# Two-layer attention and mixture-of-experts kernel: in local units 0 to 5, the next unit's maxima and shift end four steps ahead instead of three

**Profiler page.** The page is one execution under the profiler, slowest core; times in us unless marked ns, Lnnn a source line. Parts: engine busy times, 40 slices in busy tenths (PEclk is TensorE's granted clock), DMA queues, the critical chain, the costliest instruction groups (busy, mean ns, idle before and its releaser), DMA issues.

```text
span 734.1 us, 20439 instructions
## 1 busy us (share of the span) xinstructions
PE 615.2 (84%) x7679; PEld 377.7 (51%) x7679; DVE 564.4 (77%) x1265; ACT 463.6 (63%) x774; POOL 421.0 (57%) x646
## 2 busy tenths in 40 slices
PE   3567999989988879898989888898968999999960
PEld 1333445444544434344434444444423999999960
DVE  2565688788778898989898989888864778766665
ACT  3035676676676656777767776766776667566534
POOL 5016576667666462424645555566685766765763
PEclk9569999999999999999999999999999999999995
DMA  6746646645725427262635445351122233332655
GB/s 204 185 109 129 163 109 138 167 125 118 181 74 126 142 49 183 50 178 46 180 71 160 91 146 105 123 129 54 26 62 62 63 85 79 95 95 74 129 111 171
DMA packets 59004, 84.31 MB, mean 115 GB/s; under 512 B 7848, under 2 KB 48272, under 8 KB 55836
## 3 DMA queue, kind: packets, MB, share of 16 engines
q1 hardware_dynamic: 52284, 68.78, 37.1%
q0 software_dynamic: 6336, 13.71, 7.9%
q10 hardware_dynamic: 288, 0.52, 0.2%
HBM read 43.55 MB, written 37.17 MB: 110 GB/s over the span
## 4 chain that ended last, share of the span: by engine, by line
PE 46%; DVE 15%; DMA 11%; issue 9%; ACT 9%; POOL 5%; SPq 3%; POOLq 0%; DVEq 0%; ACTq 0%
PE side_ps L1502 9%; PE pair_ps L1651 8%; PE pair_ps L1663 8%; DMA arena<-parts_dram 6%; ACT probs L762 5%; PE pair_ps L1425 4%; PE pair_ps L1523 4%; DVE row_max L938 4%; POOL rows_dram L672 2%; DMA rows_dram<-rows,row_at 2%; SPq L489 2%; ACT parts L801 2%; DMA arena<-shift_t 2%; DVE row_max L940 2%; PE pair_ps L1482 2%
## 5 line engine op out<-in xcount | busy, mean ns | idle before, releaser
L762 ACT ACTIVATE probs<-pair_ps 128x1024 f32<-128x1024 f32 x272 | 275.9, 1022 | 123.2 <-PE pair_ps L1425 121.5
L1502 PE MATMUL side_ps<-probs,v_aug 128*32 128x256 f32 (+3 forms) x2048 | 159.7, 407 | 9.3 <-POOL probs L660 4.0
L647 POOL TENSOR_SCALAR_AFFINE_SELECT probs<-probs 128x512 f32<-128x512 f32 x96 | 61.3, 639 | 110.3 <-ACT probs L762 109.4
L1425 PE MATMUL pair_ps<-arena 50*128 50x256 bf16 (+3 forms) x1024 | 106.6, 284 | 19.8 <-DMA arena<-shift_t 6.7
L889 ACT ACTIVATE arena<-pair_ps,arena 128x128 f32<-128x128 f32 x284 | 81.1, 369 | 56.4 <-PE pair_ps L1651 54.8
L929 DVE TENSOR_REDUCE row_max<-pair_ps 128x4 f32<-128x768 f32 x96 | 88.9, 949 | 27.7 <-PE pair_ps L1459 27.2
L713 POOL DMA_INDIRECT outputs_dram<-arena x71 | 71.6, 1009 | 45.1 <-DVE arena L1293 32.1
L1425 PEld LDWEIGHTS pair_ps<-arena 50*128 50x128 bf16 x1024 | 32.1, 94 | 98.7 <-issue 40.9
L938 DVE TENSOR_REDUCE row_max<-pair_ps 128x2 f32<-128x1024 f32 x64 | 76.6, 1218 | 7.7 <-PE pair_ps L1482 7.4
L1502 PEld LDWEIGHTS side_ps<-probs,v_aug 128*32 128x32 f32 x2048 | 47.7, 109 | 62.5 <-issue 36.6
L940 DVE TENSOR_REDUCE row_max<-pair_ps 128x8 f32<-128x1024 f32 x64 | 77.4, 1218 | 2.7 <-PE pair_ps L1482 2.7
(11 more groups left out here) (178 smaller groups left out, 998.3 us busy)
## 6 DMA issues: line engine op xcount, KB each, us to landing
arena<-parts_dram SPq DMA_DIRECT2D x96, 192.0 KB
parts_dram<-parts SPq DMA_DIRECT2D x32, 384.0 KB
parts_dram<-parts SPq DMA_DIRECT2D x32, 256.0 KB, 2.5
pack<-in_pack SPq DMA_DIRECT2D x8, 578.0 KB, 10.0
arena<-rows_dram SPq DMA_DIRECT2D x71, 65.0 KB, 1.9
parts_dram<-parts SPq DMA_DIRECT2D x32, 128.0 KB, 2.3
arena<-parts_dram SPq DMA_DIRECT2D x32, 128.0 KB
resid<-outputs_dram POOLq DMA_DIRECT2D x6, 512.0 KB, 6.8
```

The source lines that it names most:

```text
L762: nc.scalar.activation(probs[:, n % PROBS, :], pair_ps[RING_AT["score", n][0]][:, :, :].rearrange("p b t -> p (b t)"), ACT.Exp, scale=SCAL ...
L1425: last = nc.tensor.matmul(pair[:, r, col:col + width], k_st[u % STACKS][own, gs, j * P:(j + 1) * P], q_st[u % STACKS][own, gs, q0:q0 + wid ...
L1502: last = nc.tensor.matmul(o_ps[c * VHEAD:(c + 1) * VHEAD, q0:q0 + width], v_aug[u % 2][:, j, first:first + VHEAD], probs[:, slot, r * T + ...
```

**Old kernel.**

| what | value |
|---|---|
| median of 3 runs | 737.53 us |
| the profiled execution: time, span | 735.86 us, 734.1 us |
| TensorE matmul busy | 615.2 us (84%) |
| VectorE busy | 564.4 us (77%) |
| ScalarE busy | 463.6 us (63%) |
| GpSimd busy | 421.0 us (57%) |
| share of the final chain: loads of the stacks, loads of the shift | 6%, 2% |

**Task.**

```python
# layer 1 (LOCAL), x: (8, 512, 128), 16 heads of 8
scores = einsum('bhtd,bhsd->bhts', q, k) * 8 ** -0.5
allowed = (j <= i) & (j >= i - 128)
attn = softmax(where(allowed, scores, -inf))
x = layernorm(x + (attn @ v) @ w_out.T)
# layer 2 (CAUSAL), viewed the same way: layer norm, causal attention, residual,
# layer norm, top-2 of 8 experts (128 -> 512 -> 128, gelu), residual
x = layernorm(x + ffn(x))
```

**Patch.** The number of steps between the last maxima of the next unit and the end of the unit (`LEAD`) becomes a function of the iteration. It is 4 where the unit two ahead is local (iterations -2 to 5), 3 in iterations 6 and 7, and 5 in causal ones as before. The first maxima of the unit two ahead fill the freed steps, so they begin at step 10 instead of step 11. The shift job moves with it, from step 11 to step 10. The number of maxima is the same.

```diff
 PAIRS = {LOCAL: 14, CAUSAL: 20}
-LEAD = {LOCAL: 3, CAUSAL: 5}
+
+def lead(it):
+
+    if layer(it) == CAUSAL:
+        return 5
+    return 4 if layer(it + 2) == LOCAL else 3
...
-            slots += [(u - 2, k) for k in range(n - LEAD[layer(u - 2)], n)]
+            slots += [(u - 2, k) for k in range(n - lead(u - 2), n)]
         n = steps(u - 1)
-        slots += [(u - 1, k) for k in range(n - LEAD[layer(u - 1)])]
+        slots += [(u - 1, k) for k in range(n - lead(u - 1))]
...
-    LOCAL: {0: ("xt",), 1: ("v",), 5: ("on",), 7: ("out",), 11: ("shift",)},
-    CAUSAL: {0: ("xt",), 2: ("v",), 5: ("on",), 7: ("out",), 14: ("xf",), 15: ("logits",), 16: ("shift",), 18: ("rank",)},
+    LOCAL: {0: ("xt",), 1: ("v",), 5: ("on",), 7: ("out",)},
+    CAUSAL: {0: ("xt",), 2: ("v",), 5: ("on",), 7: ("out",), 14: ("xf",), 15: ("logits",), 18: ("rank",)},
...
-    for name in JOBS[layer(it)].get(k, ()):
+    names = JOBS[layer(it)].get(k, ())
+    if it > -2 and k == steps(it) - lead(it) + (layer(it) == CAUSAL):
+        names += ("shift",)
+    for name in names:
...
-                    if real(it + 1) and k == steps(it) - LEAD[layer(it)]:
+                    if real(it + 1) and k == steps(it) - lead(it):
                         split_shift(it + 1)
```

**Estimate beforehand.** It took TensorE's waits for loads, shift and then stacks, to bound local iterations; 2 us for five iterations, 2 for iteration 0's step and 0.9 for a maximum, about 4.5 to 5 us more, gave 742.0 us, likely 737.5 to 747.

**Effect.** The edit cost 1.1% of the run time.

The changed kernel took 745.13 us (median of 12 runs, 739.96 to 751.82) against 737.1 us (median of 12, 732.92 to 741.36) of the kernel before: 8.0 us more, ratio 1.011, 95% interval 1.0075 to 1.0145. Its profiled execution took 748.58 us (span 746.8), the one of before 735.86 us (span 734.1), so the two traces lie further apart than the medians do. Ratios and intervals leave out runs more than 1.5% above the fastest of their kernel, of which the medians include one of the changed kernel (751.82 us) and one of the kernel with four steps of lead in iterations 1 to 5 only (752.15 us).

What follows compares the result with a forecast made beforehand.

Steps and rivals of the forecast that it cites:

- The stacks have no slack, and do not move with the change: Local iterations: stacks land at 151.15, first maxima at step 11 start at 151.19; the load hangs on the projection 20.4 us earlier.
- The iteration that the forecast had worked out: Local iteration that projects at 130.74 us: TensorE would stand about 2.1 us for the stacks; iteration grows by 1.1 us.
- From the landing to the next projection, 7.2 us: Same local iteration: 6.1 us with a 1.0 us shift wait before; 157.33 - 149.12 - 1.0 = 7.2 us afterwards.
- The shift waits come off nearly whole, about 4.2 us: Before step 0, five boundaries: 4.2 us goes; if stacks land early mostly, against 3 us at the start, about 736 us.
- The sum: Whole kernel: 2 + 2 + 0.9, about 4.5 to 5 us more.
- the step behind the wait of iteration 0: Iteration 0, already waiting 3.71 us for stacks at step 11: the extra step costs about 2 us, no shift wait to win.
- a maximum ahead of the projection: Iteration 0: one more maximum ahead of the projection of unit 2, 2.69 / 3 = 0.9 us.
- The term for the five iterations: Five local iterations grow by 0 to 1 us each, 2 us in all, with loads seeming to land earlier in the others.

**Why the prediction was right in direction and too low.**

The main cause of the measured 8.0 us is that the changed order asks for the stacks of the unit two ahead one step before they land. The strongest evidence is a pair of runs. With seven eighths of the bytes of these loads left out from unit 3 on, the changed kernel took 737.9 us instead of 745.1, while the same edit left the kernel before at 737.1 us. A third run agrees: with the shift early but the stacks asked for as late as before, the kernel took 738.9 us, though part of that came from a shorter iteration 0.

**The stacks have no slack, and do not move with the change: right, with one size off.** The forecast put the landing about 20.4 us after the projection, and in iterations 1 to 4 of the changed kernel it measured 19.4 to 20.6 us. It expected a wait of about 2.1 us where there was no slack and up to 1 us less elsewhere; iterations 1 to 4 waited 2.24, 1.81, 1.15 and 1.49 us, and iteration 5 not at all. The iteration that the forecast had worked out is the one with 1.15: its stacks landed 19.4 us after the projection, 1.0 us sooner than before, and it grew by 0.3 us and not by 1.1. The wait of iteration 0 grew from 3.71 to 5.74 us, as the forecast of about one step had it.

**From the landing to the next projection, 7.2 us: nearly right where the clock was full.** It measured 7.47 us in iterations 3 and 4, 8.18 in iteration 2 and 10.89 in iteration 1, which ran at half clock.

**The shift waits come off nearly whole, about 4.2 us: this step failed.** They went, but other waits came in their place. Between the two kernels with short loads, which have no stack waits in these five iterations, the earlier shift takes 4.9 us of shift waits away and gains only 0.6 us. VectorE's timeline in the changed kernel with short loads shows why:

```profile
126.82 0.86 DVE L1021 BATCH_NORM_STATS2 stats<-y 128x6 f32<-128x128 f32 x4
...
127.72 0.38 DVE L1025 BATCH_NORM_AGGREGATE mean_var<-stats 128x2 f32<-128x6 f32 x4
...
128.13 0.47 DVE L1034 TENSOR_SCALAR var_eps<-mean_var 128x4 f32<-128x4 f32 x1
...
128.58 2.90 DVE L940 TENSOR_REDUCE row_max<-pair_ps 128x4 f32<-128x768 f32 x3
129.67 0.39 PE L1436 MATMUL pair_ps<-arena 50*128 50x256 bf16 x4 [0.58 <-DVE row_max L940]
```

The layer-norm statistics of the previous unit run near the end of the iteration and put the reductions behind by about 1.8 us (126.82 to 128.58). The scores of step 0 need a PSUM pair that these reductions free, and wait 0.58 us where they had waited 1.0 us for the shift. The same reduction stood behind the shift wait in the kernel before: in its version with short loads TensorE stood from 125.33 to 126.29 us for the shift, and the first of two reductions that began at 124.88 us and took 1.81 us together ended at about 125.8 us (an estimate, half of the two). The shift wait hid a second wait of more than half its length; its row named the last of the two. Of the 4.9 us, 2.9 came back as waits for VectorE's reductions and 0.8 as one for ScalarE's copy.

**The clock: missing from the sum.** The forecast priced every wait at its own length. But the 2.24 us wait of iteration 1 was followed by about 9 us at 0.50 of the clock (the lower level, 1.2 of 2.4 GHz), and that iteration took 31.49 us against 28.35 for the next, which also waited: 3.1 us, more than the wait itself. Over the five iterations TensorE was busy 3.3 us longer with the same work. The Trainium skill's page "TensorE: Matmul & The Clock Gate", in its section on what is actually happening, describes a clock that has two levels and depends on how busy TensorE has recently been; by that rule the wait can bring the lower level, and here the trace agrees, with 0.50 behind this wait and 1.00 in the same stretch of the kernel without it. What else must hold for the drop is not shown. With four steps of lead in iterations 1 to 5 alone it came behind stack waits of 1.60 and 2.07 us and behind a wait of 1.60 us for ScalarE, but not behind a stack wait of 2.02 us. With the shift early and no stack wait at all it came behind two of five waits of 1.3 us for VectorE. So it belongs to the waits of TensorE, not to the stacks as such.

**The sum.** It was 2 us for five iterations, 2 us for the step behind the wait of iteration 0 and 0.9 us for a maximum ahead of the projection. The last was 0.7 us (46.45 to 47.17). Iteration 0 grew by 1.3 instead of 2 us, but that figure is one pair of traces: both have half clock behind the wait there, and the same work took 28.57 us in one trace and 30.44 in another. The term for the five iterations was the mis-sized one: they grew by 7.0 us (142.51 against 135.48) instead of 2. Of that 3.3 us is slower work, by the clock, and 3.8 us is more idle time: 6.7 us of stack waits and 3.1 of waits for VectorE and ScalarE's copy came, while 4.2 us of shift waits and 1.8 of smaller ones went. The predicted 742.0 us is 3.1 below the measured 745.1; the range of 737.5 to 747 held it. The forecast thought a change within 1% the likeliest, at 0.77; the measured 1.1% is the case to which it gave 0.19.

**What stays open.** Runs of one kernel lie up to 12 us apart, and kernels that differ only in their first 105 us can differ in the causal part: one with four steps of lead in iterations -1 and 0 alone had its last local projection at 212.70 us, as before (212.37), and yet took 743.8 us, with half clock in the causal part. The mean granted clock says how large this can be. It averaged 0.9405 over the 4 runs of that kernel, 0.9439 over 14 of the changed one and 0.9496 over 15 of the kernel before, taken beside the experiments. Taken as shares of the span at half clock, that is about 14 and 9 us more of it than before, worth at most 7 and 5 us, and 5 and 3 us at the price of the traced local iterations, 3.3 us for about 10 us of half clock (all estimates from these averages). So the clock can be nearly all of what the first loses (5.3 us by the medians), and 3 to 5 of the changed kernel's 8.0 us, the part traced in iteration 1 among them. Whether it falls in the causal part of a given kernel, no run here explains. The local part accounts for 9.0 us in one pair of traces, and the two short-load runs stay within 0.4% of the kernel before; beyond that nothing shows how the 8.0 us divide between the local and the causal part.

**What to carry to other kernels.**

When work is moved one step earlier in a software pipeline, list what each moved piece waits for, and compare when that arrives with the new place: here the operand landed within 0.1 us of its use, and 1.2 to 2.2 us of the step of 2.1 us were paid in four iterations of five. Before counting a wait as a gain, look for the next wait at the same place; the row of an instruction that waits for two things shows only the later one. On TensorE, price a new wait of about 2 us with the stretch behind it as well, since it may run at half clock.

**What was not expected of the hardware.**

TensorE's granted clock fell to half around single waits of 1.32, 1.60, 2.07 and 2.24 us in a stretch otherwise busy, and stayed there for about 3 to 10 us with the engine busy. It did not fall behind a wait of 2.02 us in the same kernel as those of 1.60 and 2.07, nor behind 1.81, 1.15 and 1.49 us in the changed kernel. Seven eighths of the bytes left out of five units' stack loads changed nothing in the kernel before (ratio 0.9999): how much a load moves did not matter as long as nothing waited for it.

The load of the shift, 16 KB, took 2.2 us in the chain of the kernel before:

```profile
153.75 2.25 DMA arena<-shift_t
```

The Trainium skill's page "DMA: Bandwidth & Descriptors", in its section on the anatomy of one DMA, puts the fixed cost of a transfer at about 2.0 us, apart from the bytes (for transfers issued from GpSimd; this one is issued by SyncE). The duration here is close to that.
